# A late output norm, a first sequence in PSUM banks of its own, a last sequence's reciprocals spread by TensorE, and filler matmuls

### Which function is being tuned?

```python
x = x + _layernorm(_L1_ffn_ref(_layernorm(x)))    # selected expert
x = x + _layernorm(_L2_attn_ref(_layernorm(x)))   # width-64 attention
x = x + _layernorm(_L2_ffn_ref(_layernorm(x)))    # selected expert
...
def _L2_attn_ref(X, Wq, Wk, Wv, Wpost):           # 16 heads of width 64 in 4 groups
    Q = (X @ Wq).reshape(n, s, 4, 4, 64); K = (X @ Wk).reshape(n, s, 4, 64); V = (X @ Wv).reshape(n, s, 4, 64)
    raw = jnp.einsum('bsgwe,btge->bstgw', Q, K * scale)
    attn = jax.nn.softmax(raw, axis=2)
    A = jnp.einsum('bstgw,btge->bsgwe', attn, V).reshape(n, s, 1024)
    return X + A @ Wpost
...
def _L1_ffn_ref(hidden_states, Wp1, bp1, Wp2, bp2, W1, b1, W2, b2, Wo, bo):   # layer 2 the same
    last = hidden_states[:, -1, :]                # the last token of a sequence chooses one of 8 experts
    sel = jnp.argmax(gelu(last @ Wp1 + bp1) @ Wp2 + bp2, axis=-1)
    h = gelu(jnp.einsum('bsh,bhf->bsf', hidden_states, W1[sel]) + b1[sel][:, None, :])
    reasoned = jnp.einsum('bsf,bfh->bsh', h, W2[sel]) + b2[sel][:, None, :]
    return hidden_states + 0.3 * (reasoned @ Wo + bo)
```

### What was edited?

- Selected-expert stages: `t` of a sequence is made one iteration later on ScalarE (and its addition to x one later on GpSimd); `f` gets a third buffer. TensorE runs 8, 12 and 26 matmuls of the identity by itself, into a free bank, before the first turn, behind the choice of experts, and at the end of the stage.
- Width-64 attention, first sequence: its Q goes to banks 2 to 5, its K to 6 and 7, so that the projections need not wait for the splits; its maxima alternate between banks 2-3 and 4-5. The constants are set behind the first moments. V of the first two sequences is copied by ScalarE and not VectorE.
- Last sequence: the reciprocal stands ahead of the sixth sequence's output on VectorE, a matmul with a table of ones (`head_rows`, 512 KB, loaded at the stage's start) spreads it into PSUM instead of the trip through DRAM, and the output matmul follows pair by pair.
- 10 identity matmuls at the start of the attention, and two in each step of slot 2.

```diff
 def selected_ffn(...)
-        f = [st.sb(f"f{k}", [P, T, P]) for k in range(2)]
+        f = [st.sb(f"f{k}", [P, T, P]) for k in range(3)]
...
@@ scalar (gpsimd's addition to x likewise; f[i % 2] becomes f[i % 3] throughout)
-                if s - 2 in ahead:
-                    i = s - 2
+                if s - 3 in ahead:
+                    i = s - 3
                     act.wait_ge(shift_ready, i + 1)
...
@@ tensor
+            def busy(n):
+                for _ in range(n):
+                    mm(ps[:, 5, 0:P], g.ident[:, :], g.ident[:, :], start=True, stop=True)
+
+            busy(8)
             turned(0)
...
             mm(ps[0:SEQS, 6, 0:NE], nav[:, :], at["choose_w"], start=True, stop=True).then_inc(logit_ps, 1)
+            busy(12)
...
                     last.then_inc(r_ps, 1)
+            busy(26)
 def grouped_attention(...)
-        BANK_Q, BANK_K = (0, 1, 1, 0), (1, 1)
+        LAST = SEQS - 1
+        def bank_q(i, n):
+            return (2, 3, 4, 5)[n] if i == 0 else (0, 1, 1, 0)[n]
+        def bank_k(i, n):
+            return (6, 7)[n] if i == 0 else 1
+        def bank_max(i, u):
+            return 4 if i == 0 and u % 2 == 1 else 2
@@ sync
+            sp.dma_start(head_rows[:, :, :], head_rows_dram).then_inc(head_rows_loaded, 16)
-                if s - 4 in valid:
+                if s - 4 in valid and s - 4 != LAST:
                     spread(s - 4)
@@ vector
+            def normalised_last(n):
+                if n == 0:
+                    dve.wait_ge(craw_ready, PAIRS * LAST + PAIRS)
+                dve.wait_ge(factor_ps, n + 1)
+                c = craw[LAST % 2][:, 2 * n:2 * n + 2, :]
+                nc.vector.tensor_tensor(c, c, halves(2 + n), ALU.mult).then_inc(cx_ready, 1)
...
+                if u == 0 and i3 == LAST:
+                    reciprocals(i3)
...
+                if u == 2 and i3 == LAST:
+                    for n in range(NG):
+                        normalised_last(n)
...
                 if u == 0 and i0 in valid:
                     moments("in", i0, lambda j: x[:, i0 * T + j, :], in_var)
+                    if i0 == 0:
+                        constant_columns()
@@ scalar
+                    if u == 6 and ip < 2:
+                        act.wait_ge(v_ps, ip + 1)
+                        nc.scalar.activation(V[ip][:, :, :, :], ps[:, 0, :].rearrange("p (t g d) -> p t g d", t=T, g=NG),
+                                             ACT.Copy).then_inc(v_ready, 1)
@@ tensor
+            busy(10, 1)
...
-                if S * i + u:
+                b = bank_max(i, u)
+                if i == 0 and u >= 2:
+                    pe.wait_ge(rowmax_ready, u - 1)
+                if i >= 1:
                     pe.wait_ge(rowmax_ready, S * i + u)
...
+            def factors_last():
+                pe.wait_ge(head_rows_loaded, 16)
+                pe.wait_ge(recip_ready, LAST + 1)
+                pe.wait_ge(rowmax_ready, S * SEQS)
+                pe.wait_ge(exp_done, S * SEQS)
+                for j in range(NG):
+                    for n in range(2):
+                        last = mm(ps[:, 2 + j, n * SEQ:(n + 1) * SEQ], head_rows[:, 2 * j + n, :], recip[:, :],
+                                  start=True, stop=True)
+                    last.then_inc(factor_ps, 1)
+
+            def post_last():
...
+                for pair in range(PAIRS):
+                    if pair % 2 == 0:
+                        pe.wait_ge(cx_ready, NG * LAST + pair // 2 + 1)
+                    for t in range(T):
+                        last = mm(ps[:, t, 0:P], craw[LAST % 2][:, pair, t * P:(t + 1) * P],
+                                  at["wpost"][:, pair * P:(pair + 1) * P], start=pair == 0, stop=pair == PAIRS - 1)
...
                 if u == 2 and ip in valid:
-                    pe.wait_ge(q_lo, NG * ip + 2)
+                    if ip >= 1:
+                        pe.wait_ge(q_lo, NG * ip + 2)
                     project_q(ip, 2)
...
+                if s == 2:
+                    busy(2, 7)
```

More of the change, by code:

```diff
@@ L1937, in _ @@
             with_bias(1)
-            for s in range(SEQS + 3):
+            for s in range(SEQS + 4):
                 if s + 3 in ahead:
@@ L2017, in _ @@
                     dve.wait_ge(out_ps, i + 1)
-                    if i >= 2:
-                        dve.wait_ge(t_ready, i - 1)
-                    nc.vector.scalar_tensor_tensor(f[i % 2][:, :, :], ps[:, 6 + i % 2, 0:SEQ].rearrange("p (t d) -> p t d", t=T),
+                    if i >= 3:
+                        dve.wait_ge(t_ready, i - 2)
+                    nc.vector.scalar_tensor_tensor(f[i % 3][:, :, :], ps[:, 6 + i % 2, 0:SEQ].rearrange("p (t d) -> p t d", t=T),
                                                    0.3, yb[i % 2][:, :, :], ALU.mult, ALU.add).then_inc(f_ready, 1)
                     dve.wait_ge(f_ready, i + 1)
-                    moments("out", i, lambda j: f[i % 2][:, j, :], out_var)
+                    moments("out", i, lambda j: f[i % 3][:, j, :], out_var)
                 if s - 2 in ahead:
@@ L2069, in _ @@
                     for j in range(T):
-                        last = nc.scalar.activation(t[i % 2][:, j, :], f[i % 2][:, j, :], ACT.Identity,
+                        last = nc.scalar.activation(t[i % 2][:, j, :], f[i % 3][:, j, :], ACT.Identity,
                                                     bias=shift[:, i, j:j + 1], scale=rstd["out"][:, i, j:j + 1])
@@ L2122, in _, with grouped_attention @@
                     last.then_inc(r_ps, 1)
+            busy(26)
 GQA = [("wq", NH * D64), ("wk", NG * P), ("wv", NG * D64), ("wpost", NH * D64)]
-def grouped_attention(nc, g, key):
+def grouped_attention(nc, g, key, head_rows_dram):
     SCALE = float(D64) ** -0.5
@@ L2157, in grouped_attention @@
         factor = st.sb("factor", [P, NG, 2, SEQ])
+        head_rows = st.sb("head_rows", [P, PAIRS, P])
         recip_rows = nc.dram_tensor("recip_rows", [2, HG, NG, SEQ], F32).ap()
@@ L2172, in grouped_attention @@
              "recip_ready", "recip_out", "factor_ready", "cx_ready", "out_ps", "f_ready", "out_var", "out_rstd", "fn_ready", "x_done"))
-        both_ready = st.sem("both_ready")
+        both_ready, head_rows_loaded, factor_ps = (st.sem(n) for n in ("both_ready", "head_rows_loaded", "factor_ps"))
         mrow_placed = [st.sem(f"mrow_placed{k}") for k in range(NG)]
@@ L2253, in _ @@
         def _(dve):
[L2254 to L2262, removed]
             def moments(k, i, src, done):
@@ L2274, in moments, with constant_columns @@
                 nc.vector.tensor_scalar(var[k][:, i, :], mv[k][:, i, :, 1], EPS, None, ALU.add).then_inc(done, 1)
+            def constant_columns():
+                nc.vector.memset(sum_cols[:, :, :], 0.0)
+                nc.vector.memset(ones_raw[:, :], 0.0).then_inc(constants, 1)
+                dve.wait_ge(constants, 1)
+                for j in range(NG):
+                    nc.vector.memset(sum_cols[:, j, :].rearrange("p (c r) -> p c r", r=NG)[:, :, j:j + 1], 1.0)
+                nc.vector.memset(ones_raw[0:1, :], 1.0)
+                nc.vector.memset(ones_raw[D64:D64 + 1, :], 1.0).then_inc(constants, 1)
+                dve.wait_ge(constants, 2)
+                nc.vector.tensor_copy(ones_row[:, :], ones_raw[:, :]).then_inc(constants, 1)
             def low_q(i, n):
@@ L2280, in low_q @@
                 o = Q["hi"][i % 3][:, 2 * n:2 * n + 2, :].bitcast(F32)
-                nc.vector.tensor_tensor(Q["lo"][i % 3][:, 2 * n:2 * n + 2, :], halves(BANK_Q[n]), o,
+                nc.vector.tensor_tensor(Q["lo"][i % 3][:, 2 * n:2 * n + 2, :], halves(bank_q(i, n)), o,
                                         ALU.subtract).then_inc(q_lo, 1)
@@ L2286, in low_k @@
                 o = K["hi"][i % 3][:, 2 * n:2 * n + 2, :].bitcast(F32)
-                nc.vector.tensor_tensor(K["lo"][i % 3][:, 2 * n:2 * n + 2, :], halves(BANK_K[n]), o,
+                nc.vector.tensor_tensor(K["lo"][i % 3][:, 2 * n:2 * n + 2, :], halves(bank_k(i, n)), o,
                                         ALU.subtract).then_inc(k_lo, 1)
@@ L2295, in normalised, with reciprocals @@
                 nc.vector.tensor_tensor(c, c, factor[:, n, :, :], ALU.mult).then_inc(cx_ready, 1)
+            def normalised_last(n):
[4 more added lines that the diff above has]
+                nc.vector.tensor_tensor(c, c, halves(2 + n), ALU.mult).then_inc(cx_ready, 1)
+            def reciprocals(i):
+                dve.wait_ge(sums_ps, NG * i + NG)
+                if i >= 1:
+                    dve.wait_ge(recip_out, 16 * HG * i)
+                nc.vector.reciprocal(recip[:, :], ps[:, 7, 0:SEQ]).then_inc(recip_ready, 1)
             def finished(s, u):
                 ip, i3, i4 = s - 1, s - 4, s - 5
-                if u == 0 and i4 in valid:
+                if u == 0 and i4 in valid and i4 != LAST:
                     normalised(i4, 2)
                     normalised(i4, 3)
+                if u == 0 and i3 == LAST:
+                    reciprocals(i3)
```

(68 more changed lines are left out.)

4 lines of the change are left out of this document (2 added, 2 removed).

### What does the profiler show before the change?

The page is one execution under the profiler, slowest core; times in us unless marked ns, Lnnn a source line. Parts: engine busy times, 40 slices in busy tenths (PEclk is TensorE's granted clock), DMA queues, the critical chain, the costliest instruction groups (busy, mean ns, idle before and its releaser), DMA issues. The chain is left out here.

```text
span 1247.5 us, 23834 instructions
## 1 busy us (share of the span) xinstructions
PE 954.0 (76%) x7863; PEld 737.2 (59%) x7863; DVE 725.8 (58%) x1964; ACT 572.4 (46%) x1193; POOL 457.6 (37%) x518
## 2 busy tenths in 40 slices
PE   6899885879955898894758999999945556329991
PEld 5566664769955555563535677676634445219991
DVE  4578635746655777754546666766533557535554
ACT  2566642435533567761523544544411534215552
POOL 1266554524442222212511334333422512753332
PEclk8799975979977899996868999999986967559995
DMA  8121110112230111211200110111123600111113
GB/s 269 47 63 57 53 34 13 42 39 59 54 85 1 53 54 54 71 55 45 87 1 1 36 25 23 27 36 36 44 61 85 225 3 5 33 47 40 54 48 101
DMA packets 81878, 67.56 MB, mean 54 GB/s; under 512 B 6817, under 2 KB 74696, under 8 KB 81378
## 3 DMA queue, kind: packets, MB, share of 16 engines
q1 hardware_dynamic: 77250, 57.58, 16.2%
q0 software_dynamic: 4512, 8.47, 2.1%
HBM read 39.83 MB, written 26.59 MB: 53 GB/s over the span
## 5 line engine op out<-in xcount | busy, mean ns | idle before, releaser
L444 DVE TENSOR_REDUCE a_rowmax<-a_banks 128x4 f32<-128x1024 f32 (+1 forms) x112 | 136.7, 1221 | 65.8 <-PE a_banks L689 30.8
L2228 POOL TENSOR_TENSOR a_both<-a_probs 128x512 f32<-128x512 f32 x64 | 85.6, 1338 | 165.5 <-ACT a_probs L2431 165.5
L549 ACT ACTIVATE a_probs<-a_banks 128x1024 f32<-128x1024 f32 x112 | 114.9, 1026 | 63.5 <-PE a_banks L675 49.5
L1149 POOL DMA_INDIRECT acc<-m_result,m_yb x77 | 75.5, 980 | 140.8 <-DVE m_result L1440 74.1
L2431 ACT ACTIVATE a_probs<-a_banks 128x1024 f32<-128x1024 f32 x64 | 65.5, 1024 | 91.0 <-PE a_banks L2479 91.0
L2340 DVE TENSOR_REDUCE a_rowmax<-a_banks 128x4 f32<-128x1024 f32 x64 | 78.0, 1219 | 14.6 <-PE a_banks L2459 14.6
L1549 ACT ACTIVATE m_gate<-m_banks 128x352 f32<-128x352 f32 (+1 forms) x93 | 42.8, 461 | 94.6 <-PE m_banks L1739 94.5
L1142 POOL DMA_INDIRECT rows<-m_yrow,m_idx x64 | 63.3, 989 | 43.9 <-issue 22.0
L2493 PE MATMUL a_banks<-a_probs,a_V 128*64 128x256 f32 x512 | 69.4, 392 | 0.6 <-ACT a_craw L2420 0.6
L717 PE MATMUL a_banks<-a_probs,a_V 128*32 128x256 f32 x768 | 62.9, 400 | 7.4 <-ACT a_raw L542 6.9
L1762 PE MATMUL m_banks<-e_down,m_hT_hi 128*128 (+2 forms) x231 | 63.5, 344 | 1.0 <-DVE m_result L1440 1.0
(11 more groups left out here) (359 smaller groups left out, 2820.7 us busy)
## 6 DMA issues: line engine op xcount, KB each, us to landing
rows<-fill SPq DMA_DIRECT2D x16, 520.0 KB, 4.2
a_factor<-recip_rows SPq DMA_DIRECT2D x32, 256.0 KB, 4.9
rows<-fill SPq DMA_DIRECT2D x15, 455.0 KB, 3.9
m_yb<-rows SPq DMA_DIRECT2D x77, 65.0 KB, 1.8
f_expert<-in_experts SPq DMA_DIRECT2D x16, 257.5 KB, 3.0
m_parts<-acc SPq DMA_DIRECT2D x16, 256.0 KB, 5.0
bias<-in_bias_zero SPq DMA_DIRECT2D x1, 3248.0 KB, 21.1
e_gu_lo<-in_gu SPq DMA_DIRECT2D x1, 2736.0 KB
```

The costliest lines, as they stand in the source:

```text
L444: nc.vector.reduce_max(o, src, AX).then_inc(rowmax_ready, 1)
L549: nc.scalar.activation(probs[h][:, k, :, :], ps[:, 4:6, :], ACT.Exp, scale=SCALE).then_inc(exp_done, 1)
L1149: nc.gpsimd.indirect_dma_start(acc.rearrange("k n d -> (k n) d"), bass.IndirectOffsetOnAxis(yb[b % YB][:, P:P + 1].bitcast(U32), 0), resul ...
L2228: nc.gpsimd.tensor_tensor(both[u % 4][:, :, :], p[:, :, 0, :], p[:, :, 1, :], ALU.add).then_inc(both_ready, 1)
```

### How long did it take before?

| | before |
|---|---|
| median of 3 runs (lowest, highest) | 1252.53 us (1246.25, 1261.28) |
| profiled execution, its own time / span | 1249.23 / 1247.5 us |
| mean granted TensorE clock | 0.862 of full speed |
| busy share PE / DVE / ACT / POOL | 76% / 58% / 46% / 37% |
| stage of layer 1's selected expert | first operation 577.3 us, last ends 626.6 us |
| width-64 attention | 627.8 us to 944.6 us |
| stage of layer 2's selected expert | 946.0 us to 996.4 us |

### What was expected?

Where one sequence alone goes from engine to engine, the chain of waits was taken as the time; TensorE fills the middle slots. Savings of 15 + 9.5 + 4 + 9 = 37 us gave 1215 us, range 1203 to 1229 us.

### Did it help?

Faster: a run takes 3.1% less time than it did.

The changed kernel takes 1211.04 us in the median of 4 runs (1207.58 to 1219.62), the one before 1255.04 us in the same comparison (1246.25 to 1261.28): a ratio of 0.969, with a 95% interval of 0.9646 to 0.9734. The profiled execution took 1207.58 us, its span is 1205.8 us, 41.7 us less than before.

What follows compares the result with a forecast made beforehand.

Steps and rivals of the forecast that it cites:

- End of the attention: From the last sums to the output's end: reciprocal beside the sixth output, spreading matmuls replacing the DRAM trip, 15 us less.
- Start of the attention: Up to the first scores: sixteen matmuls of 0.47 us without waits for splits, scores at about 640, 9 to 10 us less.
- Slot 2: Alternating banks and V on ScalarE shorten VectorE's part; estimated 4 us, including what the fillers give back of the clock.
- middle slots, which were forecast not to change: Middle slots of the width-64 attention: they fill TensorE and do not change.
- 6 us for the late norm: Both selected-expert stages: ScalarE waited 12.8 us for the shift; 6 us counted, with VectorE and GpSimd close behind.
- 3 us for the fillers: Selected-expert stages: 3 us for a start at the higher clock, if the fillers reach it.
- waits stay: Selected-expert stages: ScalarE's waits for the shift at the ends remain, one reason for counting only 6 of 12.8 us.
- The way to a slower kernel: Middle slots, 225 us: extra matmuls lower the granted clock; at 0.8, 56 us more, about 1270 us; chance of slower 0.02.
- idle time of TensorE: All stages with fillers: the filler matmuls lie in time when TensorE is idle; no cost was counted for them.

### Why was the prediction right in sum, and where its steps were not?

The forecast was 1215 us, from savings that add up to 37.5 us (written as 37); the kernel takes 1211.04 us. In the profiled executions the stretch that the change touches, from the opening of the first selected-expert stage to the end of the second, shrank by 40.4 us, from 420.2 to 379.9 us. The main cause is that waits were taken out where one sequence alone passes from engine to engine: 13.8 us at the end of the attention, 15.4 us from its opening to the last sums, 11.2 us in the two selected-expert stages. Without a single one of the new filler matmuls that stretch took 385.1 us, so 35.1 of the 40.4 us come without them, and the fillers add 5.3 us. A part of the 35.1 us is a higher clock: without fillers it was granted at 0.50 for the first 4.5 us of the projections and at 1.00 from there to 900 us, in the kernel before at 0.50 for their first 12.0 us. In what follows slot 2 is the time from the first matmul of the maxima to the first of the full scores, and the middle slots go from there to the last sums.

**End of the attention: forecast 15 us less, measured 13.8.** The forecast was that the reciprocal would run beside the sixth output and that a matmul would replace the trip through DRAM. It does: the last output ends 10.8 us behind the last sums and not 24.6 us. With the last sequence sent the old way again (reciprocal behind the sixth output, trip, output in one piece), that end took 14.9 us more. The forecast was a good 1 us too high because it let the last output overlap with the multiplications, pair by pair; in the trace of after VectorE's four multiplications began at 900.60 us, but TensorE was still spreading (3.62 us for eight matmuls, at a granted clock of 1.00), and the output began at 902.40 us. In TensorE's program the output stands behind all eight, and spreading plus output, 7.2 us, follow the sixth output without a gap, where the forecast had left 5 to 6 us. Up to the last output this end is bound by TensorE now.

**Start of the attention: forecast 9.5 us less, measured 10.3, by a step that was wrong twice.** The forecast counted sixteen matmuls of 0.47 us at the lower of the two clock levels (in the trace of before granted 0.50 from 633.0 to 645.0 us, and 1.00 from 645.1 to 651.7, where the four records from 646.69 us on took 0.24 us each) and concluded that without the waits the last K projection would end 5.7 us after the first projection began. The trace has two records for each of these f32 matmuls: 14 matmuls, 28 records, 24 of them up to the last K projection. At 0.47 us they would take 11.3 us. They took 5.5 us, because the clock was at its upper level (granted 1.00) from the first projection on, 0.24 us for a record. Half the work counted and half the clock assumed gave the right end by luck. What goes beyond the forecast is the 0.9 us by which the first projection itself begins earlier (4.3 and not 5.2 us after the opening). Without the fillers the same 24 records took 7.6 us: the 16 of Q, one behind the other, went from 0.43 to 0.22 us between their starts while they ran. The granted clock was 0.50 in the 4.6 us ahead of them, in which TensorE was busy for 0.7 us, 0.71 over the 7.6 us, and 1.00 behind them.

**What banks and fillers do for each other.** With the first sequence's projections and maxima in banks of their own and no fillers the start, slot 2 and the middle slots took 275.0 us, with fillers and the old shared banks 279.5 us, with both 273.0 us, with neither 286.7 us. The two gains, 11.7 and 7.2 us, aren't a sum. Own banks without fillers had a granted clock of 1.00 from 4.5 us into the projections to 900 us; shared banks without fillers had 0.50 again from 646.9 to 650.3 us, in slot 2, and from 663.9 to 670.7, where the middle slots begin. And the higher clock shortened the matmuls between the waits (four records 1.13 us at 1.00, 2.08 us at 0.50) but not the waits (1.41 us of TensorE's idle time for a split at either clock).

**Slot 2: forecast 4 us with the clock, measured 3.2 us and 1.9 us more in the middle slots, which were forecast not to change.** The own banks did it, those of Q and K and those of the maxima together, which were not put back one by one: with them slot 2 took 17.4 us without fillers and 17.9 us with them, with neither 21.3 us. So the fillers of slot 2 brought nothing on top. The copy of V on ScalarE is 0.6 us of it, as a run with that copy put back on VectorE showed. The 1.9 us of the middle slots go with the clock. Here are the last 10.5 us of slot 2 and the first 10 us of the full slots before, and the first 10.3 us of the full slots with own banks and no fillers (length; busy time of PE, PEld, DVE, ACT, POOL with the number of operations; granted clock, DMA share, GB/s):

```profile
659.60:670.10 10.50, 6.55 (x37) 3.97 (x37) 7.82 (x9) 2.54 (x5) 0.00 (x0) 0.94 0.00 1
670.10:680.10 10.00, 10.00 (x76) 7.68 (x76) 4.69 (x10) 4.25 (x7) 3.21 (x3) 0.72 0.01 2
...
658.70:669.00 10.30, 10.21 (x96) 7.07 (x93) 7.06 (x12) 5.92 (x10) 4.60 (x4) 1.00 0.01 2
```

Before, the granted clock was 0.72 there. With own banks and no fillers it stayed at 1.00, with shared banks and fillers too; with neither it was 0.75, and the middle took 245.7 us again and not 243.9. In the two kernels whose slot 2 took 21 us this fall came during TensorE's longest idle time of that slot, 1.42 us just ahead of the full slots: 0.50 was granted from 668.9 to 675.7 us before, from 663.9 to 670.7 us with neither. But with own banks and no fillers TensorE stood still for 1.45 us at the same place, and the clock stayed at 1.00. So that the longer middle comes with the fall is shown (245.83 and 245.74 us with it, 243.91 to 243.94 us in three kernels without it), and what set it off is not.

**Selected-expert stages: forecast 6 us for the late norm and 3 us for the fillers, measured 11.2 us together.** With the output norm put back the two stages took 6.6 us more, without the fillers 3.3 us more: as totals both terms of the forecast were of the right size. In the first stage the late norm is 3.4 us and the fillers 1.7 us (50.46 before, 47.07 with the norm alone, 48.76 with the fillers alone, 45.38 us with both). That these add up to the 5.1 us is partly luck, as the clock rose 2.9 us after the opening with the fillers alone and 11.9 us with both; behind the opening, at the upper clock in both, the late norm was worth 4.4 us. ScalarE's idle time for the shift went from 12.8 to 4.7 us; 3.0 of the 4.7 us lie in the last 5 us of the two stages, where the forecast had waits stay. The second stage gained 1 us more than the first, and this lies in the kernel before: its second stage took 51.5 us, the first 19.8 of them at a granted clock of 0.50, and its first stage 50.5 us, the first 16.5 of them at 0.50. In the kernel after both took 45.4 us.

What the fillers bring in the second stage isn't firm. In four kernels with the same code there it took 44.6, 45.4, 47.1 and 47.2 us, where the first stage stayed within 0.1 us; the two kernels without fillers took 47.0 and 47.5 us. In the two longer ones of the four the clock rose earlier in the stage, the 12 fillers behind the choice of experts were over 2.1 us before the weights came, and the clock fell to 0.50 again for the first expert's matmuls (with the trip put back granted 1.00 from 927.8 to 934.3 us, 0.52 from 934.6 to 941.6). Here are the first two groups of the kernel with the trip put back, and the second group of the kernel after:

```profile
934.35 1.92 PE L2109 MATMUL f_banks<-f_yT,f_expert 128*128 128x256 f32 x4 [2.08 <-DMA f_expert<-in_experts]
...
937.26 2.07 PE L2128 MATMUL f_banks<-f_hT,f_expert 128*128 128x256 f32 x4 [0.57 <-ACT f_hT L2053]
...
924.94 1.13 PE L2128 MATMUL f_banks<-f_hT,f_expert 128*128 128x256 f32 x4 [0.78 <-ACT f_hT L2053]
```

With the output norm put back TensorE stood still nearly as long there (2.03 and 1.87 us) and the granted clock stayed at 1.00 (604.0 to 610.0 and 942.7 to 947.5 us), so what decides it was not shown.

**The way to a slower kernel didn't come.** It was that the extra matmuls would cost granted clock in the full slots. The granted clock there was 1.00 with fillers (651.4 to 895.0 us) and with own banks alone (658.7 to 900.0 us).

### What carries over to other kernels?

Where a pipeline fills or drains, there is room that its full slots don't have (free banks, an idle engine): give the first and the last item a way of their own with fewer waits there, before thinking of the clock. Take the time of a dependent chain from records, with the number of records that the trace has for one matmul, and ask at which clock level they will run after the change. In this kernel filler matmuls were worth most where waits stood between the real ones (7.2 us from the opening to the last sums, with the granted clock from the opening to the first scores at 1.00 and not 0.70); once the real matmuls lay close together, they brought little (2.0 us, with 1.00 and not 0.67).

### What did the runs show of the hardware?

- An f32 matmul of 256 columns left two records, of 0.24 us each at the upper clock (granted 1.00, first K group after) and of 0.47 us at the lower (granted 0.50, first Q group before); the 8 identity matmuls of 128 columns that open a selected-expert stage left 16 records and took 3.75 us there, at a granted clock of 0.50.
- TensorE's idle time of 15.69 us at the end of the attention, with the trip through DRAM put back, was followed by 32 records of the output in 6.28 us, at a granted clock of 0.59; the same 32 without the idle time took 3.73 us, at 1.00.
- A small cost of the fillers, which the forecast had put in idle time of TensorE: in the first selected-expert stage the first matmul of an expert began 11.12 us after the opening with them and 10.64 us without, since 12 of them, 5.49 us long at the lower clock, end behind the arrival of the weights. The higher clock behind them (granted 0.50 for the first 11.9 us of the stage with them and 18.7 us without, 1.00 from there) pays it back in that stage: the second matmul group (`w2`, 4 records) took 1.13 us and not 2.07.
